# A reordered recurrent stage and a reordered start of the dense half in a two-layer vision tower

### Which function is being tuned?

```python
h = tokens(x) @ W.T + b                                   # patch embedding, 768 -> 128

# block 1: recurrence, on layernorm(h)
hidden, gate = split(x @ W_in.T + b_in)                   # 256 and 256
z = sigmoid(gate)
g = where(hidden >= 0, hidden + 0.5, sigmoid(hidden))
h_t = (1 - z_t) * h_{t-1} + z_t * g_t                     # the reference does this in logarithms
h = h + h_t @ W_out.T + b_out

# block 2: experts with normalised outputs; block 3: attention with 8 heads

# block 4: experts and a shared one, on xt = layernorm(h)
shared = silu(xt @ sw1) * (xt @ sw3) @ sw2
scores = xt @ gate_w.T                                    # the 2 best of 8, normalised sigmoids
y_e = silu(xt @ w1[e]) * (xt @ w3[e]) @ w2[e]             # hidden size 256
h = h + sum_e comb[:, e] * y_e + shared
```

### Which lines change?

In the recurrent stage each matmul group signals when its own bank is done, and ScalarE makes the sigmoid of the hidden part first and the two of the gate after it. The token tiles take three banks in turn instead of two. TensorE starts with twelve matmuls of ones, which nobody reads, before the first tokens have come. VectorE does the last token tile and the statistics of the second half before the recurrence, and moves two operations of the second block's bias and two small constants to other places. The attention weight products are spread otherwise over the banks and the stretch. The load of `m0_w2` comes before those of `wkT` and `wqT`, and half of its means before the sigmoids. GpSimd's list is reordered accordingly. One transposition of the third block stands before a group of scores instead of behind it.

In the fourth block VectorE instead of ScalarE normalises the second half. Three unread matmuls of 512 columns stand behind the ranking, and then come the transpositions, the shared expert's second product, its first product for the second half, and only then the logits. The ranks are copied out of their bank, for which TensorE waits instead of for the slots; the low part stands inside the slot arithmetic, in front of its last steps.

```diff
-        ON_ACT = (1, 7)
+        ON_ACT = (1,)
-        G_HEADS, U_HEADS = ((0, 3), (3, 6), (6, 8)), ((0, 4), (4, 8))
+        G_HEADS, U_HEADS = ((0, 2), (2, 5), (5, 8)), ((0, 4), (4, 8))
+        G_BANKS, U_BANKS = ((2, 2 * NH), (6, 0), (5, 0)), (6, 0)
+        def token_bank(i):
+            return bank[4 + i % 3]
...
@@ loads
+            sp.dma_start(m0_w2[:], t["m0_w2"]).then_inc(w2_ld, 16)
-            for dst, name in ((wqT, "wqT"), (wkT, "wkT")):
+            for dst, name in ((wkT, "wkT"), (wqT, "wqT")):
                 sp.dma_start(dst, t[name]).then_inc(att_qk_ld, 16)
             sp.dma_start(gru_wo[:], t["gru_wo"]).then_inc(gru_o_ld, 16)
-            sp.dma_start(m0_w2[:], t["m0_w2"]).then_inc(w2_ld, 16)
@@ GpSimd
             split_w1(0)
-            split_w1(1)
             root(1, 1)
-            split_w1(2)
-            split_w1(3)
+            for e in range(1, 5):
+                split_w1(e)
             gru_bias(1)
-            split_w1(4)
             split_w1(5)
+            centre_w2(0, 4)
+            root(2, 0)
+            centre_w2(4, 8)
+            product(0)
             split_w1(6)
-            root(2, 0)
-            product(0)
-            centre_w2(0, 4)
-            centre_w2(4, 8)
+            split_w1(7)
             product(1)
-            split_w1(7)
@@ ScalarE
             def gru_sigmoids(hf, c):
-                act.wait_ge(gru_mm, HG * hf + c + 1)
                 if hf:
                     act.wait_ge(gru_scan, c + 1)
-                act.activation(gf[:, c], bank[2 + c][:], ACT.Sigmoid, bias=gru_bn[:, c:c + 1], scale=-1.0)
-                act.activation(gz[:, c], bank[2 + c][:], ACT.Sigmoid, bias=gru_b[:, 2 + c:3 + c])
-                act.activation(gs[:, c], bank[c][:], ACT.Sigmoid, bias=gru_b[:, c:c + 1]).then_inc(gru_sig, 1)
+                act.wait_ge(gru_mm, 2 * (HG * hf + c) + 1)
+                act.activation(gs[:, c], bank[c][:], ACT.Sigmoid, bias=gru_b[:, c:c + 1]).then_inc(gru_s, 1)
+                act.wait_ge(gru_mm, 2 * (HG * hf + c) + 2)
+                act.activation(gz[:, c], bank[2 + c][:], ACT.Sigmoid, bias=gru_b[:, 2 + c:3 + c]).then_inc(gru_z, 1)
+                act.activation(gf[:, c], bank[2 + c][:], ACT.Sigmoid, bias=gru_bn[:, c:c + 1],
+                               scale=-1.0).then_inc(gru_sig, 1)
...
             high_part(0, 0)
-            act.wait_ge(smalls_ld, 16)
-            act.wait_ge(dve_step, 1)
+            act.wait_ge(w2_ld, 16)
+            for e in range(HT):
+                ins = w2_mean_of(e)
+            ins.then_inc(act_step, 1)
+            act.wait_ge(gru_b_rdy, 1)
             gru_sigmoids(0, 0)
             gru_sigmoids(0, 1)
-            products_out(0)
             normalise(1, 1)
             high_part(1, 1)
-            products_out(1)
...
             silu(0)
             silu(1)
-            normalise(7, 1)
             high_part(7, 1)
@@ TensorE
             def tokens(i):
...
-                if i >= 2:
-                    pe.wait_ge(tok_ev, i - 1)
+                if i >= 3:
+                    pe.wait_ge(tok_ev, i - 2)
...
-            for i in range(NT - 2):
+            pe.wait_ge(ones_rdy, 1)
+            for _ in range(12):
+                pe.matmul(bank[2][:, 0:P], ones[:], ones[:], start=True, stop=True)
+            pe.wait_ge(consts, 1)
+            for i in range(NT - 1):
                 tokens(i)
             transposes(0, 0)
-            tokens(NT - 2)
+            tokens(NT - 1)
             pe.wait_ge(gru_split, 1)
             gru_in(0)
-            tokens(NT - 1)
             pe.wait_ge(att_qk_ld, 16 * 2)
-            head_products(0)
...
+            head_products(0)
             pe.wait_ge(tok_ev, NT)
             head_products(1)
-            head_products(2)
             transposes(1, 1)
             gru_project(0)
             pe.wait_ge(small_ev, 1)
+            pe.wait_ge(der_hi, 1)
             gru_in(1)
+            head_products(2)
             pe.wait_ge(att_vo_ld, 16 * 2)
+            pe.wait_ge(der_hi, 2)
             head_outputs(0)
-            head_outputs(1)
...
             transposes(2, 0)
+            pe.wait_ge(gru_cand, HG + 1)
+            head_outputs(1)
...
             scores(0, 0)
+            transposes(5, 1)
             scores(0, 1)
-            transposes(5, 1)
...
+            def keep_clock(dst, n):
+                for _ in range(n):
+                    pe.matmul(dst[:], xH[:, 0:P], xH[:, 0:HC], start=True, stop=True)
             w13_products(0)
             ranks()
+            keep_clock(bank[2], 3)
+            transposes(7, 1)
             w2_products(0)
-            transposes(7, 1)
-            logits(7, 1, m1_gate)
             x_ready(7)
             w13_products(1)
+            logits(7, 1, m1_gate)
             w13_products(2)
@@ VectorE
             def candidate(hf, c):
-                v.wait_ge(gru_sig, HG * hf + c + 1)
+                v.wait_ge(gru_s, HG * hf + c + 1)
...
-            for i in range(NT):
-                if i == NT - 2:
-                    low_part(0, 0)
-                if i == NT - 1:
-                    candidate(0, 0)
-                tokens_out(i)
-                if i == 0:
-                    centred_b2()
-                if i == HT - 1:
-                    aggregate(0, 0)
-                if i == HT:
-                    normalise(0, 0, bank[3])
+            tokens_out(0)
+            centred_b2()
+            tokens_out(1)
+            gru_constants()
+            tokens_out(2)
+            tokens_out(3)
+            aggregate(0, 0)
+            parts_of_b2()
+            tokens_out(4)
+            normalise(0, 0, bank[3])
+            tokens_out(5)
+            tokens_out(6)
+            low_part(0, 0)
+            tokens_out(7)
             aggregate(1, 1)
+            candidate(0, 0)
             scan(0, 0)
...
                 step(v.tensor_tensor(late[:], rank, ends[:], ALU.is_ge))
+                v.tensor_copy(rank_s[:], rank).then_inc(rank_ev, 1)
+                v.wait_ge(rank_ev, 1)
...
+                low_part(7, 1)
                 step(v.tensor_tensor(late[:], late[:], over_base[:].unsqueeze(1).broadcast_to([P, HT, E0]), ALU.mult))
-                step(v.tensor_tensor(place[:], rank, late[:], ALU.add))
+                step(v.tensor_tensor(place[:], rank_s[:], late[:], ALU.add))
...
             gated(0)
+            normalise(7, 1, bank[7])
             slots()
             accumulate(0)
-            low_part(7, 1)
+            gated(1)
             biased_best(1)
-            gated(1)
+            gated(2)
             sigmoid_gates(1)
-            gated(2)
```

More of the change, by code:

```diff
@@ L204, in build @@
         late = sb("late", [P, HT, E0])
+        rank_s = sb("rank_s", [P, HT, E0])
         place = sb("place", [P, HT, E0])
@@ L272, in build @@
         gru_mm = sem("gru_mm")
+        gru_s = sem("gru_s")
+        gru_z = sem("gru_z")
         gru_sig = sem("gru_sig")
+        gru_b_rdy = sem("gru_b_rdy")
+        ones_rdy = sem("ones_rdy")
         gru_cand = sem("gru_cand")
@@ L340, in build @@
         rank_mm = sem("rank_mm")
+        rank_ev = sem("rank_ev")
         slot_rdy = sem("slot_rdy")
@@ L370, in build, with head_bank @@
         U1, FIRST = len(DENSE), 5
-        ON_ACT = (1, 7)
+        ON_ACT = (1,)
         BETA_UNITS = (5, 14)
-        G_HEADS, U_HEADS = ((0, 3), (3, 6), (6, 8)), ((0, 4), (4, 8))
+        G_HEADS, U_HEADS = ((0, 2), (2, 5), (5, 8)), ((0, 4), (4, 8))
+        G_BANKS, U_BANKS = ((2, 2 * NH), (6, 0), (5, 0)), (6, 0)
+        def head_bank(i):
+            b, at = G_BANKS[i]
+            n = G_HEADS[i][1] - G_HEADS[i][0]
+            return bank[b][:, at:at + n * (D + 1)].rearrange("p (n d) -> p n d", d=D + 1)
+        def token_bank(i):
+            return bank[4 + i % 3]
         def y0(u):
@@ L461, in _ @@
             g.memset(eps_c[:], EPS)
-            step(g.memset(ones[:], 1.0))
+            g.memset(ones[:], 1.0).then_inc(ones_rdy, 1)
+            g.wait_ge(ones_rdy, 1)
             step(g.tensor_copy(ones_r[:], ones[:]))
@@ L513, in product @@
                 g.wait_ge(gru_cand, HG + c + 1)
+                g.wait_ge(gru_z, HG + c + 1)
                 g.tensor_tensor(gz[:, c], gz[:, c], gs[:, c], ALU.mult).then_inc(gru_prod, 1)
             def centre_w2(e0, e1):
-                g.wait_ge(act_step, 1)
+                g.wait_ge(act_step, 1 + e0 // HT)
                 g.tensor_tensor(w2c[:, e0:e1], m0_w2[:, e0:e1],
@@ L620, in _ @@
             scatter(1)
+            gate_power(3, 1, 2)
             scatter(2)
-            gate_power(3, 1, 2)
             scatter(3)
@@ L658, in gru_sigmoids @@
             def gru_sigmoids(hf, c):
-                act.wait_ge(gru_mm, HG * hf + c + 1)
                 if hf:
                     act.wait_ge(gru_scan, c + 1)
-                act.activation(gf[:, c], bank[2 + c][:], ACT.Sigmoid, bias=gru_bn[:, c:c + 1], scale=-1.0)
-                act.activation(gz[:, c], bank[2 + c][:], ACT.Sigmoid, bias=gru_b[:, 2 + c:3 + c])
```

(86 more changed lines are left out.)

### What does the profiler show before the change?

How to read it: one execution, slowest core, us unless ns; L and a number is a source line. 1 busy time by engine, 2 the same in 40 slices (tenths; PEclk the granted TensorE clock), 3 DMA queues, 4 the chain that set the end, 5 groups by cost and what they waited for, 6 DMA issues and landing times. The chain is left out here.

```text
span 206.5 us, 4098 instructions
## 1 busy us (share of the span) xinstructions
PE 182.5 (88%) x1345; PEld 160.4 (78%) x1345; DVE 138.8 (67%) x500; ACT 103.7 (50%) x316; POOL 99.6 (48%) x128
## 2 busy tenths in 40 slices
PE   0687979799999789897899999869999999899991
PEld 0687877699788578675669798758889999889891
DVE  0176396497999998978799756854845444356575
ACT  2001478869889967993945561523223544232220
POOL 6247369758477476429999510278500000037300
PEclk9999999999999999999999999988999999999999
DMA  6959999200000000000000000079340111111103
GB/s 120 415 241 381 371 402 380 82 3 0 0 3 2 2 0 3 0 0 5 0 0 3 0 3 0 2 196 380 131 124 0 41 38 51 53 28 51 43 0 102
DMA packets 11909, 18.86 MB, mean 91 GB/s; under 512 B 1112, under 2 KB 8176, under 8 KB 11632
## 3 DMA queue, kind: packets, MB, share of 16 engines
q1 hardware_dynamic: 11040, 17.37, 23.8%
q0 software_dynamic: 512, 1.05, 1.7%
q10 hardware_dynamic: 336, 0.17, 0.8%
HBM read 15.58 MB, written 3.01 MB: 90 GB/s over the span
## 5 line engine op out<-in xcount | busy, mean ns | idle before, releaser
L800 ACT ACTIVATE gru<-bank 128x512 f32<-128x512 f32 x20 | 11.9, 597 | 32.1 <-PE bank L840 32.1
L613 POOL DMA_INDIRECT x_all<-ys,slot x8 | 7.7, 968 | 38.4 <-DMA ys<-w2c 36.2
L567 POOL TENSOR_TENSOR h<-h,x_all 128x512 f32<-128x512 f32 x15 | 19.2, 1279 | 11.3 <-DVE x_all L1419 8.3
L490 POOL TENSOR_TENSOR rstd<-ve,expo 128x4 f32<-128x4 f32 x8 | 8.6, 1069 | 27.4 <-DVE ve L1248 27.3
L1519 DVE TENSOR_TENSOR gru<-gru,bank 128x512 f32<-128x512 f32 x20 | 13.6, 686 | 10.4 <-PE bank L840 7.4
L861 PE MATMUL bank<-x_all 128*128 128x128 f32 x96 | 13.7, 306 | 7.4 <-DMA x_all<-in_x 6.9
L1194 PEld LDWEIGHTS bank<-m_w,gru 128*128 128x128 f32 x160 | 19.1, 192 | 0.6
L724 ACT ACTIVATE sqy<-bank 128x128 f32<-128x128 f32 x64 | 16.8, 279 | 5.3 <-PE bank L959 5.3
L1194 PE MATMUL bank<-m_w,gru 128*128 128x128 f32 x160 | 19.4, 275 | 0.0
L861 PEld LDWEIGHTS bank<-x_all 128*128 128x128 f32 x96 | 13.1, 219 | 7.9 <-POOL iota L486 6.9
L1419 DVE SCALAR_TENSOR_TENSOR x_all<-bank,coef,m_gamma 128x128 f32<-128x128 f32 x64 | 18.0, 345 | 0.6
(11 more groups left out here) (265 smaller groups left out, 510.0 us busy)
## 6 DMA issues: line engine op xcount, KB each, us to landing
m_w<-in_m_w SPq DMA_DIRECT2D x1, 3456.0 KB, 18.2
x_all<-in_x SPq DMA_DIRECT2D x1, 1536.0 KB, 6.9
x_all<-in_m_w SPq DMA_DIRECT2D x4, 384.0 KB, 4.5
x_all<-in_x SPq DMA_DIRECT2D x1, 1152.0 KB, 8.4
att_w<-in_m_w SPq DMA_DIRECT2D x3, 384.0 KB, 4.7
m_w<-in_m_w SPq DMA_DIRECT2D x2, 512.0 KB, 4.9
xs<-nothing SPq DMA_DIRECT2D x1, 960.0 KB, 20.4
ys<-w2c SPq DMA_DIRECT2D x15, 64.0 KB, 1.5
```

What stands on the lines that cost most here:

```text
L490: g.tensor_tensor(half(rstd, hf), half(ve, hf), expo[:], ALU.pow).then_inc(ln_rstd, 1)
L567: g.tensor_tensor(half(h, hf), half(h, hf), uu[:, u % 2], ALU.add).then_inc(added, 1)
L800: act.activation(sa[:, q % 3], bank[q % 3][:], ACT.Silu).then_inc(silu_rdy, 1)
```

### How long did it take before?

| | |
|---|---|
| time, median of 3 runs (lowest to highest) | 209.77 us (208.74 to 210.84) |
| the profiled execution: its time, its span | 208.24 us, 206.5 us |
| TensorE busy | 182.5 us (88%) |
| VectorE busy | 138.8 us (67%) |
| ScalarE busy | 103.7 us (50%) |
| GpSimd busy | 99.6 us (48%) |
| TensorE's granted clock, mean; from 130 to 140 us | 0.99; 0.87 |
| TensorE busy from 30 to 40, 40 to 50, 50 to 60 us | 7.33, 10.00, 10.00 us |

### What was predicted before the run?

TensorE was taken to stand still in two stretches for normalised tiles that other engines deliver late. 209.8 - 3.6 (recurrent stage) - 2.6 (dense half) = 203.6, with 0.6 given back: 204.2 us, range 201.5 to 207.0.

### What happened to the run time?

Change in run time: -3.8%.

The changed kernel takes 201.82 us (median of four executions, 201.67 to 202.53) against 210.16 us (208.74 to 210.84) of the kernel before: a ratio of 0.962, 95% interval 0.956 to 0.968. That is faster by 8.3 us; 5.6 were forecast, as 204.2 us. The time lies inside the range, near its lower end.

What follows compares the result with a forecast made beforehand.

Steps and rivals of the forecast that it cites:

- The dense half: Fourth block: 1.1 us less TensorE waiting before the logits and 1.5 us from a clock that stays up, together 2.6 us.
- The recurrent stage's waits: Recurrent stage: first transposes 1.2 us earlier, VectorE's chain freed by 2.4 us, projection near 28.4 us instead of 32.05.
- The recurrent stage's size: Recurrent stage: earlier tiles and a shorter VectorE chain were counted as 3.6 us off the kernel's 209.8 us.
- The opening products: Start of the kernel: matmuls on ones warm a clock, but the second token load sets that stretch; no gain counted.
- The three unread products behind the ranking: Fourth block: three 0.23 us matmuls nobody reads, counted with other moves towards 1.1 us of wait and 1.5 us of clock.
- The 0.6 us given back: Allowance of 0.6 us taken off the gain for new collisions, above all GpSimd's root behind the weight splits.
- Late slots: Fourth block: slots come about 1.7 us later, but their products have several us to spare.

### Why was the prediction right in direction and too small?

The forecast was 204.2 us from 209.8, and 201.8 us came. The main cause of the 8.3 us is the reordered recurrent stage: with it alone the kernel took 204.46 us against 210.44, 6.0 us, about 4.1 of it shorter waits and 1.9 a clock that fell in most executions of the old order. The dense half alone took 208.16 us, 2.3 us.

- **The recurrent stage's waits: right.** 3.6 us were counted for transposes, sigmoids and VectorE's chain that come earlier. The forecast had the recurrence's output projection near 28.4 us; it came at 28.23 (before: 32.05). It had TensorE's wait for the tile normalised behind the stage's residual stay; it did, 0.75 us instead of 1.27. The input matmuls came 1.0 us earlier where 1.2 were said, and VectorE's candidate, which takes the first sigmoid, 2.9 us. (The forecast called that sigmoid the gate's; it is the hidden part's.) Against the executions of the kernel before whose clock stayed up (seven of twenty, median 208.55 us), the stage wins 4.1 us. How the 4.1 us split between the sigmoid order, the third token bank and VectorE's list was read from the trace only; no run divided them.
- **The recurrent stage's size: the step that failed.** The term of 3.6 us came from one profiled execution, 208.24 us long, in which the clock never fell in that stage, and was taken off a median of 209.8. In thirteen of twenty executions the kernel before has a mean clock of 0.973 to 0.982 and takes 1.9 us longer (median 210.41 against 208.55). The trace of a kernel with only the dense half changed shows where: the clock is at the lower of its two levels, 1.2 GHz, from 30.5 to 37.2 us, that projection takes 3.78 us instead of 2.05, and 2.0 us are lost. With TensorE's idle gaps in the old stage filled by ten unread products, and nothing reordered, the kernel took 208.52 us against 210.16 (ratio 0.992 to 1.000), with eight of ten executions at the higher clock instead of four of thirteen. So about 1.9 of the stage's 6.0 us, an estimate from the two groups, is this loss of clock. The new order isn't free of a fall: its trace has one from 26.7 to 30.0 us. But its executions, 201.67 to 202.53 us, have no second group. The table of times had the hint: the profiled execution was 1.5 us below the median.
- **The opening products: right in size, with luck in the reason.** They were given no gain, as the second load of tokens was said to set that stretch; without them the kernel took 202.10 us against 201.82, with overlapping ranges. But its trace has no wait for that load, and the first transposes come 1.3 us later (19.77 against 18.50). Of that 0.8 us comes back by the second block: the changed kernel's output projection of the recurrence takes 2.90 us at the lower clock, this one's 2.05.
- **The dense half: nearly the right sum, half the mechanism.** 2.6 us were counted, 1.1 for TensorE's wait before the logits and 1.5 for the clock behind it; 2.3 us came. By the traces these two alone were worth half a microsecond at most. In the kernel before VectorE's accumulation, which adds an expert's output to the result and frees its bank, ended at 148.05 us, and the second product that needs the bank began at 148.55; and its profiled execution, with that fall, took 208.24 us, between two without any fall (mean clock 1.00), 208.10 and 208.49. What ends next is the gates: their power on GpSimd queues behind scatters of 1.26 us each, and VectorE had two products of 0.64 us between the gates and the accumulation. The changed lists put two scatters (2.5 us) and two products (1.3 us) fewer ahead of the accumulation and have slots that come 1.9 us later in their stretch; that leaves 1.9 us, and by the traces the accumulation's lead grows by as much, from 3.5 to 5.4 us. With the changed dense half but the gates in their old order, the kernel took 207.37 us instead of 201.82. The forecast didn't name that move. The move alone was not run; as TensorE did not wait for the accumulation in the kernel before, it would not have moved that product either (argued from the trace). So, by the traces, both were needed.
- **The three unread products behind the ranking: unneeded for the clock.** Without them it stayed at 1.00 in that stretch and the kernel took 202.31 us, 0.5 us more, with overlapping ranges.
- **The 0.6 us given back: right in kind, wrong in place.** It was meant for new collisions, above all GpSimd's root of the layer norm behind weight splits. That root was not late (it started 0.1 us after its operand). TensorE's lead fell from 6.7 to 5.7 us at a new wait for the accumulation, 1.0 us.
- **Late slots: right in size, but not free.** The slots, by which tokens are scattered to their experts, were said to come 1.7 us later, with several microseconds to spare; they kept 1.7 us (132.95 to 131.29) of the 3.5 us by which their stretch began earlier, so they were 1.9 us later, and TensorE has no wait for the products that use them. But the scatters wait for the slots and the gate power for the scatters: with the gates in their old order the power started at 139.76 us with the new dense half and at 138.47 with the old one, 1.3 us later, and the slots were as much later.
- **Left out:** the transposition moved in the third block, which cut a wait of 1.48 us to 0.26 and is worth 0.7 us of lead in the trace; no run had it alone.

The Trainium skill, in "TensorE: Matmul & The Clock Gate", section "What's actually happening", states that the clock has only the two levels and that the point at which it rises varies between runs of one kernel. The traces here show the two levels (0.50 and 1.00), and the kernel before, with the same instructions, has a mean clock of 0.973 to 1.00; here it is a fall that comes in some executions and not in others. In "Perfetto Trace Analysis", section "Tensor Engine Instruction (MATMUL, LD_WEIGHTS)", the Trainium skill says that GpSimd, VectorE and ScalarE are strict first-in first-out. The trace of the kernel with the gates in their old order agrees for GpSimd: an operand ready at 135.2 us was used at 139.76, after the scatters listed before it.

### What carries over to other kernels?

Compare the profiled execution's time with the median before taking a sum of rows off the median: where they differ, look at the granted clock of every execution, because a stretch of TensorE can lose its clock in most executions (by their mean clock thirteen of twenty here) and show nothing in the one that was profiled. A wait that ends last on TensorE isn't yet what sets a stage: follow the next bank it needs to the engine that frees it, here half a microsecond behind. In an in-order list of DMA issues, a 1.7 us operation that the next stage hangs on belongs in front of those that have slack.

### What was not expected of the hardware?

In that stage the same instructions with nearly the same gaps kept the clock in one execution and lost it in another. In the kernel before's trace the stretch from 28 to 34 us is at 1.00 with waits of 1.14 and 0.43 us; with only the dense half changed the wait in the same place is 1.13 us, and the clock is at half from 30.5 us for nearly seven microseconds.

The four traces with the opening products (the changed kernel, the one with the recurrent stage alone, without the products behind the ranking, with late gates) all have a fall of the clock between 24 and 30 us; the one without them has none, and its kernel takes 0.3 us longer, with overlapping ranges. Whether the one causes the other was not tested. In the changed kernel's trace the fall, at 26.7 us, came after a stretch in which TensorE was busy throughout (2.00 of 2.00 us from 24 to 26 us), with sixteen matmuls of one column in it.
